# Row statistics taken where X is written, the second expert bias added in the gather stages, the result stored by pairs

### What is the reference?

```python
def _layernorm(x, axis=-1, eps=1e-05):
    m = jnp.mean(x, axis=axis, keepdims=True)
    v = jnp.var(x, axis=axis, keepdims=True)
    return (x - m) / jnp.sqrt(v + eps)
...
# f0: 8 experts, 2 for each row. f3: 32 experts, 4 for each row, and a shared expert z
y = jnp.einsum('etf,ehf->eth', hmid, w2) + b2[:, None, :]
out = jnp.einsum('eth,te->th', y, combine)
...
# f3
return (y + we[:, None] * (h @ w2e + b2e), None)
...
x = x + _L0_xattn_ref(ctx_1024, ctx_1024, _layernorm(x, axis=-1), ...)
x = x + _L0_ffn_ref(_layernorm(x, axis=-1), ...)
x = x + _L1_xattn_ref(_layernorm(x, axis=-1), ...)
x = x + _L1_ffn_ref(_layernorm(x, axis=-1), ...)
x = x + _L2_xattn_ref(_layernorm(x, axis=-1), ...)
x = x + _L2_ffn_ref(_layernorm(x, axis=-1), ...)
x = x + _L3_xattn_ref(_layernorm(x, axis=-1), ...)
x = x + _L3_ffn_ref(_layernorm(x, axis=-1), ...)
return x
```

### Which lines change?

The 16 `bn_stats` are taken out of `norm_statistics` except in a0, and `raw`, where they write, lives through the whole program. They are issued where X gets its last value of a part: in the attention pipeline at the head of a step for the batch two steps back, in f2's `add_product` after each pair, in f1 after each addition, in f0's `collect` after each batch. The stage `add_product` of f0 and f3 is gone: `collect` transposes the combine weights pair by pair, multiplies them with the biases, and adds the product to X ahead of the pair's sums. `combine` is widened to 128 columns, whose unused ones GpSimd clears in `norm_statistics` before the loads there. For the banks that this needs, the weight rounding has two PSUM banks in place of four and the context products three in place of four. The last stage `store` is gone: f3's `collect` stores each pair of batches once it is summed.

```diff
-def norm_statistics(nc, layer, X, mean, rstd, scale, loads, zeros=(), ones=(), bias_load=None):
+def norm_statistics(nc, layer, X, raw, mean, rstd, scale, loads, zeros=(), ones=(), bias_load=None, fresh=False):
...
-        raw = m.sb("raw", [P, B, 6])
...
-                with dve.Fori(0, B // 8) as j:
-                    for k in range(8):
-                        nc.vector.bn_stats(out=row(raw, 8 * j + k), in_=row(X, 8 * j + k)).then_inc(halves, 1)
-                dve.wait_ge(halves, B)
+                if fresh:
+                    with dve.Fori(0, B // 8) as j:
+                        for k in range(8):
+                            nc.vector.bn_stats(out=row(raw, 8 * j + k), in_=row(X, 8 * j + k)).then_inc(halves, 1)
+                    dve.wait_ge(halves, B)
...
+                    if inside(i, -2):
+                        dve.wait_ge(resid_done, i - 1)
+                        nc.vector.bn_stats(out=row(raw, i - 2), in_=row(X, i - 2)).then_inc(measured, 1)
...
+                run(LAST + 2, 1)
...
-def store(nc, X, out):
-    with ExitStack() as stack:
-        stored = stack.enter_context(nc.semaphore("stored"))
-        with nc.Block() as block:
-
-            @block.sync
-            def _(sp):
-                sp.dma_start(out.rearrange("b p d -> p b d"), X[:, :, :]).then_inc(stored, 16)
-                sp.wait_ge(stored, 16)
-
...
+                        if measure:
+                            dve.wait_ge(added, G // 2 * i + k + 1)
+                            for x in (b, b + 1):
+                                nc.vector.bn_stats(out=row(raw, x), in_=row(X, x)).then_inc(measured, 1)
...
-                nc.gpsimd.memset(combine[:, :, E:], 1.0).then_inc(numbered, 1)
+                nc.gpsimd.memset(combine[:, :, E:E + 2], 1.0).then_inc(numbered, 1)
...
-def collect(nc, layer, X, ident, gathered, rows, slot, share, K, weights=None):
+def collect(nc, layer, X, raw, ident, gathered, rows, slot, share, K, combine, b2, E, weights=None, out=None):
 
     NB = 8 // K
     with ExitStack() as stack:
         m = Pool(nc, stack, layer + "_collect")
         index, turn, y = m.sb("index", [P, NB, K], I32), m.sb("turn", [P, B]), m.sb("y", [P, NB, K, D])
-        index_ready, added = m.sem("index_ready"), m.sem("added")
+        index_ready, added, measured = m.sem("index_ready"), m.sem("added"), m.sem("measured")
+        cT, stored = m.sb("cT", [E, 2, 2 * P]), m.sem("stored")
+        PS = stack.enter_context(nc.psum_tensor(f"{layer}_collect_ps", [P, 8, 512], F32))
+        t_done, t_copied, r_done, r_added = (m.sem(n) for n in ("t_done", "t_copied", "r_done", "r_added"))
+
+        def bias_products(pe, p):
+            if p:
+                pe.wait_ge(t_copied, p)
+            for k in range(2):
+                last = nc.tensor.transpose(PS[:, 0, k * P:(k + 1) * P], combine[:, 2 * p + k, :], ident[:, :])
+            last.then_inc(t_done, 1)
+            pe.wait_ge(t_copied, p + 1)
+            if p >= 2:
+                pe.wait_ge(r_added, p - 1)
+            for k in range(2):
+                last = nc.tensor.matmul(PS[:, 1 + p % 2, k * D:(k + 1) * D], cT[:, p % 2, k * P:(k + 1) * P], b2[0:E, :], start=True, stop=True)
+            last.then_inc(r_done, 1)
+
+        def copy_turned(act, p):
+            act.wait_ge(t_done, p + 1)
+            if p >= 2:
+                act.wait_ge(r_done, p - 1)
+            nc.scalar.activation(cT[:, p % 2, :], PS[0:E, 0, 0:2 * P], ACT.Copy).then_inc(t_copied, 1)
+
         if weights is not None:
-            PS = stack.enter_context(nc.psum_tensor(f"{layer}_collect_ps", [P, 8, 512], F32))
             rounding, context = weights
-            round_weight, turn_weight, copy_weight = weight_rounding(nc, m, PS[:, 4:8, :], *rounding)
-            move_context, context_product, copy_context, _ = context_products(nc, m, PS[:, 0:4, :], *context)
+            round_weight, turn_weight, copy_weight = weight_rounding(nc, m, PS[:, 6:8, :], *rounding)
+            move_context, context_product, copy_context, _ = context_products(nc, m, PS[:, 3:6, :], *context)
             PLACED = (range(0, 5), range(5, 10), range(10, UNITS))
+            BIASES = (range(0, 3), range(3, 5), range(5, 7))
         with nc.Block() as block:
 
             if weights is not None:
@@ -1406,20 +1427,45 @@
                 @block.tensor
                 def _(pe):
                     for k in range(3):
+                        for p in BIASES[k]:
+                            bias_products(pe, p)
                         for u in PLACED[k]:
                             context_product(pe, u)
                         turn_weight(pe, k)
+                    bias_products(pe, 7)
 
                 @block.scalar
                 def _(act):
                     for k in range(3):
+                        for p in BIASES[k]:
+                            copy_turned(act, p)
                         for u in PLACED[k]:
                             copy_context(act, u)
                         copy_weight(act, k)
+                    copy_turned(act, 7)
 
                 @block.sync
                 def _(sp):
                     move_context(sp)
+
+            else:
+
+                @block.sync
+                def _(sp):
+                    for p in range(B // 2):
+                        sp.wait_ge(added, K * (2 * p + 2))
+                        sp.dma_start(out[2 * p:2 * p + 2, :, :].rearrange("b p d -> p b d"), X[:, 2 * p:2 * p + 2, :]).then_inc(stored, 16)
+                    sp.wait_ge(stored, 16 * B // 2)
+
+                @block.tensor
+                def _(pe):
+                    for p in range(B // 2):
+                        bias_products(pe, p)
+
+                @block.scalar
+                def _(act):
+                    for p in range(B // 2):
+                        copy_turned(act, p)
 
             @block.gpsimd
             def _(pool):
@@ -1443,36 +1489,58 @@
                         dve.wait_ge(added, K * (b - NB + 1))
                     nc.vector.tensor_copy(index[:, u, :], row(slot, b)).then_inc(index_ready, 1)
 
-                def sums(b, u):
+                def add_biases(p, w):
+
+                    dve.wait_ge(r_done, p + 1)
+                    nc.vector.tensor_tensor(X[:, bass.ds(2 * p, 2), :], X[:, bass.ds(2 * p, 2), :], PS[:, 1 + w, :].rearrange("p (b d) -> p b d", b=2),
+                                            ALU.add).then_inc(r_added, 1)
+
+                def sums(b, u, p):
+                    if u % 2 == 0:
+                        dve.wait_ge(r_added, p + 1)
                     dve.wait_ge(gathered[u], 16 * K // NB * (b - u) + 16 * K)
                     for k in range(K):
                         if k or not isinstance(b, int) or b:
                             dve.wait_ge(added, K * b + k)
                         nc.vector.scalar_tensor_tensor(row(X, b), y[:, u, k, :], row(share, b)[:, k:k + 1], row(X, b), ALU.mult, ALU.add)\
                           .then_inc(added, 1)
+
+                def measure(b):
+                    dve.wait_ge(added, K * (b + 1))
+                    nc.vector.bn_stats(out=row(raw, b), in_=row(X, b)).then_inc(measured, 1)
                 for u in range(NB):
                     take_index(u, u)
                 if weights is not None:
                     for k in range(3):
                         round_weight(dve, k)
                         for u in range(NB):
-                            sums(NB * k + u, u)
+                            if u % 2 == 0:
+                                add_biases((NB * k + u) // 2, u // 2)
+                            sums(NB * k + u, u, (NB * k + u) // 2)
                             take_index(NB * k + NB + u, u)
+                            measure(NB * k + u)
                     for u in range(NB):
-                        sums(B - NB + u, u)
+                        if u % 2 == 0:
+                            add_biases((B - NB + u) // 2, u // 2)
+                        sums(B - NB + u, u, (B - NB + u) // 2)
+                        measure(B - NB + u)
                     return
-                for u in range(NB):
-                    sums(u, u)
-                    take_index(NB + u, u)
-                with dve.Fori(1, B // NB - 1) as j:
-                    for u in range(NB):
-                        sums(NB * j + u, u)
-                        take_index(NB * j + NB + u, u)
-                for u in range(NB):
-                    sums(B - NB + u, u)
-
-
-def mixture(nc, layer, X, ident, below, gathered, router, router_bias, b2, weights, shared_blob, E, F, K, gated, later=None):
+                def pair(p, w, more):
+                    add_biases(p, w)
+                    for u in range(2):
+                        sums(2 * p + u, u, p)
+                        if more:
+                            take_index(2 * p + 2 + u, u)
+                pair(0, 0, True)
+                pair(1, 1, True)
+                with dve.Fori(1, B // 4 - 1) as j:
```

(97 more changed lines are left out.)

1 line of the change is left out of this document (added).

### Where does the old version spend its time?

The page is one execution under the profiler, slowest core; times in us unless marked ns, Lnnn a source line. Parts: engine busy times, 40 slices in busy tenths (PEclk is TensorE's granted clock), DMA queues, the critical chain, the costliest instruction groups (busy, mean ns, idle before and its releaser), DMA issues. The chain is left out here.

```text
span 1735.9 us, 32213 instructions
## 1 busy us (share of the span) xinstructions
PE 1215.1 (70%) x8039; PEld 860.4 (50%) x8041; DVE 995.7 (57%) x2406; ACT 700.6 (40%) x1369; POOL 655.4 (38%) x832
## 2 busy tenths in 40 slices
PE   2995539997738849868599676699435288898500
PEld 1664526775525524336477464477333156777400
DVE  4884353333659953994488623688455745555433
ACT  2883104432338845673288401488210013333200
POOL 2771023221827700310277310477100006555375
PEclk9996559999869979978699855699655599989855
DMA  4332022222711110020111000444200004435333
GB/s 127 117 129 74 25 78 63 64 63 73 209 36 42 31 56 0 0 86 18 39 37 36 18 0 4 143 144 139 118 30 1 18 1 128 133 115 128 99 101 121
DMA packets 107975, 123.31 MB, mean 71 GB/s; under 512 B 19219, under 2 KB 94844, under 8 KB 106492
## 3 DMA queue, kind: packets, MB, share of 16 engines
q1 hardware_dynamic: 96476, 85.71, 15.6%
q0 software_dynamic: 11136, 30.42, 6.7%
q10 hardware_dynamic: 288, 6.29, 0.9%
HBM read 89.85 MB, written 32.51 MB: 70 GB/s over the span
## 5 line engine op out<-in xcount | busy, mean ns | idle before, releaser
L349 POOL TENSOR_TENSOR a_t<-a_t,a_mx 128x512 f32<-128x512 f32 x256 | 267.2, 1050 | 118.8 <-DVE a_mx L367 110.6
L361 DVE TENSOR_TENSOR a_t<-a_ps,a_bias 128x512 f32<-128x512 f32 x256 | 169.5, 683 | 78.5 <-PE a_ps L489 71.3
L1374 PE MATMUL f_re_ps<-f_w_in,f_re_xT 128*128 x544 | 187.9, 470 | 0.0
L505 PE MATMUL a_ps<-ident,a_p 128*128 128x128 f32 x1024 | 170.6, 290 | 19.2 <-ACT a_p L441 10.6
L433 ACT ACTIVATE a_pT<-a_ps 128x512 f32<-128x512 f32 x256 | 152.5, 596 | 48.4 <-PE a_ps L505 47.7
L367 DVE TENSOR_REDUCE a_mx<-a_t 128x4 f32<-128x512 f32 x256 | 170.1, 676 | 0.0
L441 ACT ACTIVATE a_p<-a_t 128x512 f32<-128x512 f32 x256 | 160.1, 627 | 24.8 <-POOL a_t L349 24.7
L1257 POOL DMA_INDIRECT f_re_xg<-f_rows_in,f_re_index x136 | 131.4, 966 | 57.3 <-issue 57.0
L505 PEld LDWEIGHTS a_ps<-ident,a_p 128*128 128x128 f32 x1024 | 110.2, 144 | 84.1 <-issue 71.0
L1308 DVE TENSOR_TENSOR f_re_hin<-f_re_ps,f_bias 128x256 f32<-128x256 f32 (+1 forms) x136 | 68.4, 503 | 120.6 <-PE f_re_ps L1374 115.6
L1383 PE MATMUL f_re_ps<-f_w_out,f_re_hT 128*128 x512 | 135.4, 386 | 0.0
(11 more groups left out here) (298 smaller groups left out, 2278.0 us busy)
## 6 DMA issues: line engine op xcount, KB each, us to landing
f_rows_out<-f_re_y SPq DMA_DIRECT2D x136, 128.0 KB, 1.7
f_w_out<-in_L_w SPq DMA_DIRECT2D x16, 512.0 KB, 5.6
f_w_in<-in_L_w SPq DMA_DIRECT2D x8, 1024.0 KB, 5.0
a_kM<-in_ctxT SPq DMA_DIRECT2D x256, 16.0 KB, 1.7
a_vraw<-in_ctx SPq DMA_DIRECT2D x32, 128.0 KB, 2.1
f_w_in<-in_L_w SPq DMA_DIRECT2D x8, 512.0 KB, 4.0
f_rows_in<-f_np_xn SPq DMA_DIRECT2D x16, 256.0 KB, 2.1
a_kM<-a_KT SPq DMA_DIRECT2D x256, 16.0 KB, 1.7
```

Of the source, the lines that this page charges most:

```text
L349: nc.gpsimd.tensor_tensor(tc_, tc_, mx[:, c, :].unsqueeze(2).to_broadcast([P, T4, P]), ALU.subtract)\
L361: nc.vector.tensor_tensor(t_sb[:, c, :].rearrange("p (t s) -> p t s", t=T4), ps_s[:, c, :].rearrange("p (t s) -> p t s", t=T4), b.unsqueez ...
L505: last = nc.tensor.transpose(ps_t[turned_in(u, c)][:, t * P:(t + 1) * P], p_sb[:, c, t * P:(t + 1) * P], ident[:, :])
L1374: last = nc.tensor.matmul(PS[:, 2 + u, 0:FG], xT[:, u, d, :], w_in[:, one(expert(1)), d, :].rearrange("p o n -> p (o n)"), start=(d == 0), ...
```

### How long did it take before?

| what | value |
|---|---|
| time, median of 3 runs | 1735.9 us (1725.68 to 1735.99) |
| the profiled execution's own time | 1737.61 us |
| its span, on which all times of the trace are counted | 1735.9 us |
| granted TensorE clock, mean of the span | 0.812 of full speed |
| PE busy | 1215.1 us (70%) |
| DVE (VectorE) busy | 995.7 us (57%) |
| ACT (ScalarE) busy | 700.6 us (40%) |
| POOL (GpSimd) busy | 655.4 us (38%) |
| `bn_stats`, L146, 128 of them | 409 ns each |
| indirect DMA of `collect`, L1431, 96 of them | 97.5 us, 1015 ns each |

### What happened to the run time?

New time over old: 0.9759, so faster.

The kernel after the change takes 1690.32 us (median of 4 runs, 1684.95 to 1695.68), the kernel before 1732.24 us beside it (1725.68 to 1735.99). The ratio is 0.9759, 95% interval 0.9733 to 0.9786: 2.4% or 42 us faster. The profiled execution took 1691.36 us, its span is 1689.6 us, 46.3 us shorter than the span before; its mean granted TensorE clock is 0.826.

A forecast was written before the change was run, and what follows sets the result against it. The prediction took the kernel as a row of stages with different limits, priced stage by stage. Its terms, 45 + 20 + 6 - 4 - 9 = 58 us saved, gave 1678 us; it expected 1680 us, range 1662 to 1702.

The forecast's parts named there:

- The main cause: Bias stages of f0 and f3, with their boundaries: removing them saves 45 us, all on the path.
- The end of the kernel: After the last sum: storing by pairs leaves a 256 KB pair, a good 2 us plus closing; 6 us saved.
- the statistics stages, 20 us forecast: Seven statistics stages lose 5.4 us of VectorE time; f1 saves 5.4 us, a3 nothing, together about 20 us.
- the others lie between, about 3 us each: Statistics stages other than those of a3 and f1, with loads beside VectorE's work: about 3 us saved each.
- attention, forecast to hide every moved `bn_stats`: Attention steps: the moved 409 ns `bn_stats` should hide in VectorE's waits for scores, 1.1 us per step.
- 4 us for tails: Ends of four attentions, f1 and f2: tails cost about 4 us.
- f0's gather stage, 9 us forecast: f0's gather gives back 9 us: about 12 us added on VectorE, TensorE's products ahead of context products with fewer banks.
- f3's gather was to hide its additions: f3's gather, paced by GpSimd's indirect DMAs: additions of 0.69 us hide, as VectorE idles 3.11 us before the last batch.

### Why was the prediction right in the whole and off in several terms?

The forecast was faster with a time of 1680 us, in the range 1662 to 1702; measured were 1690.3 us, 42 us less than the 1732.2 us of the kernel before, where 58 had been summed.

**The main cause was the one forecast, at its size.** The expert parts f0 and f3 had a stage of their own for the combine weights times the second biases, in which nothing else ran, priced at 45 us for the two. By the traces it was 43.9 us. With these stages put back and the rest of the change kept, the kernel took 1720.9 us, 30.6 us more by the medians and 32.5 us by the spans of the two traces: about the 43.9 us less the 10.2 us that the same work costs in f0's gather stage.

**The end of the kernel was right.** Storing the result pair by pair was forecast at 6 us; from the last sum to the end it went from 10.3 to 3.7 us. A 256 KB transfer of SyncE lands 2.1 us after its issue (the normalized rows), so little more than one such transfer is left behind the last sum. The Trainium skill, page "DMA: Bandwidth & Descriptors", section "Anatomy of one DMA — SWDGE (gpsimd) path", gives for GpSimd's queue a fixed 2.0 us plus the bytes at 436 GB/s, an estimate of 2.6 us at this size; on SyncE's queue the 2.1 us measured decide. The trace agrees in that most of the time is fixed: a 16 KB load on SyncE's queue takes 1.7 us.

**First missed term: the statistics stages, 20 us forecast, 15.4 measured.** The step was "the others lie between, about 3 us each" for stages whose loads run beside the 5.4 us of `bn_stats`. Those of a1, a2 and f2 gave 3.6, 1.9 and 2.8 us, but f0's gave 1.3 us and f3's 0.5 us. f1's, which has no loads, gave 5.6 us where 5.4 were forecast, and a3's, for which nothing was counted, grew by 0.4 us. In f3 the vector chain now ends at 1216.4 us and the stage at 1226.5 us. Timeline after, and the DMA issues in that window (KB each, us to landing):

```profile
1212.78 0.35 ACTq L171 DMA_DIRECT2D f_bias<-in_L_b  x1
...
1214.16 0.40 SPq L137 DMA_DIRECT2D f_r_rw<-in_L_gw  x1
...
1216.21 0.18 DVE L165 SCALAR_TENSOR_TENSOR f_r_rstd<-f_stats_t 128x16 f32<-128x16 f32 x1
1226.51 0.74 DVE L628 TENSOR_SCALAR f_np_xn<-X,f_r_mean,f_r_rstd 128x256 f32<-128x256 f32 x2 [10.13 <-PEq L80]
```

```profile
f_bias<-in_L_b ACTq DMA_DIRECT2D x1, 4096.0 KB, 12.3
```

A 4 MB broadcast of the experts' first biases is issued at the start of the stage, and no one waits for it there; the stage waits for three small loads. Yet in all five traces the next stage begins 1.4 to 1.8 us after the broadcast lands (here at 1212.78 + 12.3 = 1225.1 us), whether the small loads are issued 0.01 us behind it, as before the change, or 1.4 us behind it, as now. The broadcast moves at 341 GB/s. The Trainium skill, page "DMA: Bandwidth & Descriptors", section "Specifications", names about 358 GB/s as one core's limit to HBM. The trace is just under it; that this limit sets the time is not shown by a run. Before the change VectorE already waited 5.75 us at this place, which could be seen: the shorter chain only lengthened the wait. That the broadcast is what holds the small loads is read from these times; no run moved it. The clearing of the combine columns, which now stands ahead of the small loads, is not seen to cost anything here: with the clearing kept and the `bn_stats` back in this stage it took 16.3 us, and 16.5 us before the change. In f0 the same is seen at a smaller size: a 2 MB broadcast takes 7.0 us, and VectorE's wait at the end of the stage grew from 1.48 to 4.75 us.

**Second missed term: attention, forecast to hide every moved `bn_stats`.** The step was an average: 71.3 us of VectorE's waits for scores over the 64 steps of the four attentions, 1.1 us each, against the 0.41 us of a `bn_stats`. In a0, a2 and a3 it held: these pipelines changed by 0.0, +0.7 and -0.8 us. In a1 it did not. There VectorE had 0.2 us to spare in a steady step; 12.1 of the 15.0 us that it waited for scores in a1 lay in the first three steps. One thing that makes a1's steps tighter can be seen: the update of X reads a mask factor and takes 0.89 us, where that of a2 takes 0.41 us. a1 grew by 4.1 us, 3.5 of them between its first step and its last, and with the `bn_stats` taken out of it again it was back at 123.7 us. f1 gave back 1.8 us likewise (207.3 us without them). The forecast had 4 us for tails, the last `bn_stats` behind a stage's last batch, in four attentions, f1 and f2. That a1 and f1 together cost 5.9 us, with 3.5 us of them in no tail, is near to it by luck. By the medians the whole move of the measurement is worth 11.2 us (1701.5 us with it undone).

**Third missed term: f0's gather stage, 9 us forecast, 11.1 measured, and for a reason only half named.** The prediction named first about 12 us of added work of VectorE, eight additions and sixteen `bn_stats`, then that TensorE's bias products stand ahead of its context products with fewer PSUM banks. The runs show TensorE's amount of work. Without the bias products the stage took 54.9 us with all sixteen `bn_stats` still there (before: 54.0); with the products but without the `bn_stats` it took 63.9 us, and with both 65.1 us. The fewer banks were there in all three. Before the change TensorE began 7.8 us into this stage, behind a load, and was done 11.6 us before VectorE. The bias products and their transposes bring 17.1 us of its 19.7 us of added busy time, and 5.5 us of waits for the copies and additions between them. TensorE now begins at once, and still its last instruction ends 19.0 us later in the stage than before, 7.4 us behind the old end; VectorE needs another 3.6 us for the last pair. After the change VectorE's wait of 11.16 us for the last pair's product looked like a fault of order, but with that product moved ahead of the last context products VectorE only waited at the end of the stage instead, 10.53 us, and the stage shrank by 1.6 us.

**f3's gather was to hide its additions, and did.** The stage still grew by 1.9 us, which the forecast had at nothing, and by 1.6 us with all bias work taken out of it. So most of the growth belongs to what was left there: the stores between the gathers or the changed loop over pairs. The traces show where it arises: GpSimd waits 22.7 us in this stage for VectorE to hand it row numbers, before the change 20.2 us. No run tells the two causes apart.

The terms the other way round: 58 us forecast, less 1 us in the bias stages, 5 in statistics, 2 in f0's gather, 2 in a1 and f1 beyond the 4 us allowed, and 2 in f3's, gives 46, the 46.3 us between the two spans. The misses nearly all go the same way, so the total is not right by their cancelling: the saving was smaller than summed by over a quarter, and the time lies in the range because the range reached 22 us above the forecast. The 42 us of the medians lie 4 us below the 46.3, no more than single runs of one kernel differ.

### What carries over to other kernels?

A stage of its own in which every engine waits for a small chain cost its full length here, and folding it into a later stage pays if an engine there has room; ask each engine separately, since here TensorE's room was what ran out while VectorE's load was the visible change. An average wait over four similar loops says nothing of the one that is tighter: read a steady step of each. And where a stage ends with loads, taking work off its vector chain gives only the distance to the next bound, for which the wait at the stage's end in the trace before is the measure.

### What did the runs show of the hardware?

The f2 part, the same instructions but for sixteen `bn_stats`, took between 75.7 and 83.9 us in five traces. The windows in its middle show why (columns: stretch, us, busy us of PE, PEld, DVE, ACT, POOL, then granted clock, DMA share, GB/s): before; after; with the `bn_stats` back; with the last pair's product early.

```profile
1030.00:1050.00 20.00, 17.03 (x65) 13.55 (x65) 4.12 (x11) 1.19 (x2) 2.54 (x2) 0.65 0.00 1
```

```profile
1012.00:1032.00 20.00, 13.40 (x59) 10.45 (x58) 5.43 (x14) 2.77 (x4) 2.53 (x2) 0.82 0.00 1
```

```profile
1017.00:1037.00 20.00, 9.18 (x56) 7.86 (x56) 9.22 (x27) 2.79 (x4) 2.53 (x2) 0.92 0.00 1
```

```profile
1007.00:1027.00 20.00, 9.28 (x57) 7.86 (x56) 9.12 (x26) 2.79 (x4) 2.53 (x2) 0.93 0.01 1
```

The mean of the granted clock in 20 us of the same stage is 0.65 in one trace and 0.92 or 0.93 in two others, a mixture of the levels 0.5 (1.2 GHz) and 1.0 (2.4 GHz). In the trace before, 65 matmuls are busy 17.0 us, 262 ns each; with the `bn_stats` back 56 are busy 9.2 us, 164 ns each. The two traces with the higher clock are those in which the part is short, 75.7 and 76.5 us. Two kernels that differ only in f0's gather (after, and with the product early) differ here by 4.9 us, so it is not this part's code; that it is chance is the likely reading, with one trace of each kernel. The Trainium skill, page "TensorE: Matmul & The Clock Gate", section "What's actually happening", says that the number of slow matmuls at a kernel's start varies from run to run of one kernel. These traces fit that, in the middle of a program and between kernels; each kernel has one trace here. It may be one reason why runs of one kernel here spread over 10 us, and it is why small differences were read from single stages and not from totals. The traced execution with the `bn_stats` back has a span of 1690.8 us, where that kernel's median is 1701.5 us, and the short f2 is part of that.
